# The row sums of a decoder kernel's last unit, its q copies, and the order of its tail

## The chip, the cores and the metric

The kernel runs on all 8 NeuronCores of one Trainium2 chip. A core has five engines with queues of their own, joined only by semaphores: TensorE (PE, with its weight loads as PEld), VectorE (DVE), ScalarE (ACT), GpSimd (POOL) and SyncE (SP), which issues most DMAs here. The metric is the device time in microseconds (us) of the slowest core.

## The reference, cut to what matters

A decoder layer over 32 sequences of 128 tokens with 128 channels: a gated linear recurrence ("mixer"), a cross attention of 16 heads of 8 channels that keeps only the 32 largest of 128 scores in each row, and a quantised feed-forward part, each followed by a layer norm.

```python
# attention
Q, K, V = queries @ Wq + bq, keys @ Wk + bk, values @ Wv + bv     # split in 16 heads
scores = einsum('bhqe,bhke->bhqk', Q, K) / sqrt(8)
top_vals, top_idx = top_k(scores, 32)            # the rest becomes -inf
A = softmax(sparse, axis=-1)
context = einsum('bhqk,bhke->bhqe', A, V) @ Wo + bo
x = layernorm(x + attention);  x = layernorm(x + ffn(x))
```

## The kernel before

Each core has 4 sequences. The mixer runs in three groups (sequence 0; sequence 1; sequences 2 and 3), the output part (rest of the attention, feed-forward, store) in three groups as well (f = 0: sequences 0 and 1; f = 1: sequence 2; f = 2, the last: sequence 3). The attention is cut in 32 units u of two heads each, 8 to a sequence. A unit passes through: `scores` (PE into PSUM), `scores_copy` (ACT to SBUF), four rounds of `top` on DVE (`max` finds 8 values, `match_replace` strikes them out; round r of unit u is `top.4u+r`), `gaps` and `falls` on POOL (score less the 32nd value, score less the largest), `turn_gaps` (PE transposes), `signs` (ACT), `rank` (PE), `barred` (ACT), `weigh` and `bar_rest` (PE, building the masked exponents in PSUM), `exps` (ACT, into prT) and `times_v` (PE).

The order of all of this is one list written out by hand, `ORDER` (lines 110 to 185), of entries `step.n`. Every engine walks the whole list and issues, in that order, what it has of each step; it then waits only by semaphores. So an entry that is moved changes its place in the queues of exactly those engines that have work in it. Nothing is planned at run time. The steps `warm`, `idle` and `pad` are filler matmuls.

What the change touches:

- `q_copy(g)` (line 1195, ACT) copies the projected q of group g from PSUM to qT, one quadrant of 32 partitions (4 heads, 2 units) at a time, with a bias, and counts `q_ready` after each. `scores(u)` (line 1680) waits for the quadrant of its unit. `weigh(0)`, `project_values(2)`, `on_turn(0)` and `hidden_bias(0)` wait for all four of a group, since they write its PSUM bank.
- Unit 31 has a path of its own: `last_exps` (ACT) makes the exponentials of all its scores, `probs_last` (line 990, DVE) masks them (`masked`, two operations, one for each head), takes the reciprocals of the row sums (`last_rden`) and scales (`pr`). The row sums come from ACT: `sum_of_top(31)` (line 1281) sums the exponentials of the 32 top values. Then `probs_turn.31`, `.32` (PE transposes), `exps.31`, `.32` (ACT copies), `times_v.31`, `.32` (PE), and the last norm and feed-forward of sequence 3.
- `carry_cum(1)` (line 947, DVE) is a scan over `seeds` (POOL); `carry(1)` (POOL, tiles ce and fin) waits for it, and stands in POOL's queue ahead of `gaps(2)`.
- `x_turn` (line 1597) and `xs_turn` (PE, line 1488): the first needs `idents_made` from POOL, the second `xs` from DVE. The chain that starts with `xs_turn` (xn, convolution, silu, `project_dt`, `dt_exp`) leads to unit 0.

Of the kernel before, what the change touches and what calls it, by code (L numbers as in the profile page):

```python
# [21 lines left out]
ALU = mybir.AluOpType  # L22
ACT = mybir.ActivationFunctionType
# [72 lines left out]
def head_masks():  # L96
# [14 lines left out]
    xs.0 setup_idents.0 squares.0 rms.0 setup.0 warm.0 x_turn.0 warm.1 xs_turn.0 xn.0 conv.0 warm.2 ctx_turn.0  # L111
# [8 lines left out]
    top.2 scores.1 conv.2 top.3 scores_copy.1 conv_sigmoid.1 top.4 gaps.0 conv_exp.2 silu.1 top.5 project_dt.1  # L120
    falls.0 scores.2 top.6 conv_cap.2 project_values.1 dt_exp.1 scores_copy.2 weigh.0 top.7 v_copy.1 dt_cap.1
    scores.3 k_copy_low.1 top.8 gaps.1 turn_gaps.0 project_gate.1 softplus.1 v_attn_copy.0 falls.1 top.9 signs.0
    rope.1 gate_exp.1 top.10 k_copy_high.1 pad.0 mixer_residual.1 rank.0 v_attn_copy.1 cum.1 scores_copy.3 vin.1
    barred.0 pad.1 scores.4 top.11 conv_sigmoid.2 cap_cum.1 bar_rest.0 top.12 ctx_turn.2 decay.1 exps.0
# [23 lines left out]
    top.61 rank.12 scores.16 times_v.9 top.62 times_v.10 barred.12 scores_copy.16 top.63 turn_gaps.13 inverse.0  # L148
    scores.17 top.64 signs.13 bar_rest.12 times_v.11 scores_copy.17 rank.13 top.65 falls.13 exps.12 scores.18
    barred.13 weigh.13 scores_copy.18 gaps.14 top.66 exps.13 bar_rest.13 falls.14 turn_gaps.14 top.67 scores.19  # L150
    top.68 signs.14 gaps.15 weigh.14 rank.14 barred.14 residual.1 top.69 times_v.12 falls.15 times_v.13
# [87 lines left out]
def decoder_kernel(nc, x, ctx, early, late, in_proj_w, weights, w1, w2, ffn_bias, out):  # L239
    with ExitStack() as es:  # L240
# [581 lines left out]
        def _(v):  # L822
# [220 lines left out]
        def _(a):  # L1043
# [383 lines left out]
            def copy_weights(_):  # L1427
# [13 lines left out]
                "q_copy": q_copy, "ctxT_copy": ctxT_copy, "k_copy_low": k_copy_low, "k_copy_high": k_copy_high,  # L1441
# [492 lines left out]
```

## Time and profile before

| | before |
|---|---|
| device time, median of 3 runs | 137.29 us (137.18 to 140.33) |
| the profiled execution's own time | 137.35 us |
| its span on the slowest core (core 5) | 135.6 us |
| spans of the eight cores | 134.0 to 135.6 us |
| busy: PE, DVE, ACT, POOL | 119.6, 117.2, 110.3, 87.9 us |

The span runs from the first to the last instruction of a core; the execution's own time holds what lies around it too. Busy time is the sum over an engine's instructions. Core 5 is the core whose trace is read, unless another is named.

### The profile page before, as it was taken

Reading aid. Unit: us, or ns where it says so; the run is one execution under the profiler, and the core shown is the slowest. Engines: PE = TensorE matmul, PEld = TensorE weight load, DVE = VectorE, ACT = ScalarE, POOL = GpSimd, SP = SyncE. Lnnn points to the kernel's source line nnn. Section 1 sums busy time; section 2 is a strip of 40 time slices with the busy share of each in tenths; the row PEclk is TensorE's granted clock in tenths of the full one; section 3 lists DMA queues with packets and bytes.
Section 4 is the critical chain, followed back from the end, with each engine's and each line's share of the span. In section 5 each row is a group of like instructions: output and inputs, shape, how many; then the busy total and the mean of one; then the engine's idle time right before and its main releaser. Section 6 shows DMA issues by size and latency. Waiting matters only on the chain.

```text
span 135.6 us, 3339 instructions; the slowest of 8 cores (134.0 to 135.6 us)
## 1 busy us (share of the span) xinstructions
PE 119.6 (88%) x847; PEld 93.2 (69%) x847; DVE 117.2 (86%) x696; ACT 110.3 (81%) x361; POOL 87.9 (65%) x180
## 2 busy tenths in 40 slices
PE   5799989989867999999689998899999888898990
PEld 3577667768654967887477876777768767767770
DVE  5439498998999999999999999999999999993342
ACT  4268988998779689888998489979898999998651
POOL 7987357897799397997896348723848584450410
PEclk9999999999999999999998699999999999999998
DMA  3892000000000000000000000000000000010001
GB/s 70 166 265 85 2 5 5 0 0 0 0 2 5 0 0 0 2 0 7 0 0 0 5 2 2 2 0 0 5 2 0 0 5 0 2 39 2 5 0 39
DMA packets 3069, 2.46 MB, mean 18 GB/s; under 512 B 229, under 2 KB 2794, under 8 KB 3050
## 3 DMA queue, kind: packets, MB, share of 16 engines
q1 hardware_dynamic: 2906, 2.18, 6.5%
q8 instruction: 7, 0.11, 0.3%
q14 instruction: 12, 0.10, 0.3%
q10 hardware_dynamic: 144, 0.07, 0.2%
HBM read 1.99 MB, written 0.26 MB: 17 GB/s over the span
## 4 chain that ended last, share of the span: by engine, by line
PE 40%; ACT 24%; POOL 15%; DVE 9%; issue 9%; ACTq 0%; POOLq 0%
PE ps_probsT L1464 12%; PE ps_rank L1464 6%; PE ps_scores L1464 6%; PE ps_ctx L1464 5%; DVE top L843 4%; DVE rest L863 3%; ACT qT L1047 3%; PE ps_rank L1702 3%; ACT barredT L1313 3%; PE ps_e L1464 3%; PE ps_d L1464 3%; ACT prT L1330 2%; POOL fall L784 2%; ACT signT L1304 2%; POOL convdiag L656 2%
## 5 line engine op out<-in xcount | busy, mean ns | idle before, releaser
L843 DVE MAX8 top<-rest 128x8 f32<-128x128 f32 x192 | 45.9, 282 | 0.0
L863 DVE MATCH_REPLACE8 rest<-top,rest 128x128 f32<-128x128 f32 x130 | 35.0, 278 | 0.0
L784 POOL TENSOR_TENSOR fall<-sc_sb,top 128x256 f32<-128x256 f32 x31 | 19.5, 631 | 8.6 <-PE ps_probsT L1464 7.2
L774 POOL TENSOR_TENSOR gap<-sc_sb,top 128x256 f32<-128x256 f32 x31 | 19.1, 616 | 5.2 <-DVE top L843 2.7
L1464 PE MATMUL ps_scores<-kmaskT,qT 128*128 128x256 f32 x62 | 20.1, 407 | 0.1
L1464 PE MATMUL ps_probsT<-ident_sb,fall 128*128 128x128 f32 x124 | 19.5, 281 | 0.0
L1313 ACT ACTIVATE barredT<-ps_rank,cst 128x256 bf16<-128x256 f32 x31 | 14.7, 474 | 3.9 <-PE ps_rank L1464 3.0
L1464 PEld LDWEIGHTS ps_probsT<-ident_sb,fall 128*128 128x128 f32 x124 | 16.9, 198 | 0.9 <-issue 0.5
L863 DVE MATCH_REPLACE8 rest<-top,sc_sb 128x128 f32<-128x128 f32 x64 | 17.2, 277 | 0.0
L1464 PEld LDWEIGHTS ps_ctx<-vaug,prT 128*128 128x128 f32 x120 | 15.4, 191 | 0.6 <-ACT prT L1330 0.2
L843 DVE MAX8 top<-sc_sb 128x8 f32<-128x128 f32 x64 | 15.1, 278 | 0.7 <-ACT sc_sb L1047 0.7
L1464 PE MATMUL ps_ctx<-vaug,prT 128*128 128x9 f32 x120 | 15.0, 244 | 0.0
L1464 PE MATMUL ps_probsT<-half,zeros 128*128 128x256 bf16 x56 | 12.4, 276 | 2.9 <-ACT prT L1330 2.1
L1330 ACT ACTIVATE prT<-ps_probsT 128x256 f32<-128x256 f32 x31 | 11.8, 380 | 3.7 <-PE ps_probsT L1464 3.5
L1306 ACT ACTIVATE nonzeroT<-signT 128x256 bf16<-128x256 bf16 x31 | 12.9, 417 | 1.0
L1702 PE MATMUL ps_rank<-ident_sb,gap 128*128 128x128 f32 x62 | 12.5, 284 | 1.3 <-ACT barredT L1313 1.2
L1047 ACT ACTIVATE sc_sb<-ps_scores 128x256 f32<-128x256 f32 x31 | 11.7, 377 | 1.6 <-PE ps_scores L1464 1.6
L1304 ACT ACTIVATE signT<-ps_rank 128x256 bf16<-128x256 f32 x31 | 11.9, 384 | 0.7 <-PE ps_rank L1702 0.7
L1464 PEld LDWEIGHTS ps_probsT<-half,zeros 128*128 128x128 bf16 x56 | 5.8, 105 | 7.4 <-issue 4.0
L1464 PEld LDWEIGHTS ps_scores<-kmaskT,qT 128*128 128x128 f32 x62 | 9.6, 195 | 1.4 <-issue 1.0
L863 DVE MATCH_VALUE_LOAD rest<-top,rest 128x8 f32 x130 | 10.3, 79 | 0.0
L1702 PEld LDWEIGHTS ps_rank<-ident_sb,gap 128*128 128x128 f32 x62 | 7.2, 145 | 3.8 <-issue 2.8
(334 smaller groups left out, 282.4 us busy)
## 6 DMA issues: line engine op xcount, KB each, us to landing
w_sb<-in_w SPq DMA_DIRECT2D x2, 256.0 KB
wts<-in_weights SPq DMA_DIRECT2D x2, 192.0 KB, 5.2
win_sb<-in_in_proj_w SPq DMA_DIRECT2D x1, 256.0 KB, 5.5
cst<-in_late SPq DMA_DIRECT2D x1, 204.5 KB, 5.5
x_sb<-in_x SPq DMA_DIRECT2D x1, 192.0 KB, 6.8
ctx_sb<-in_ctx SPq DMA_DIRECT2D x1, 192.0 KB, 7.1
out<-out_sb SPq DMA_DIRECT2D x1, 128.0 KB, 1.9
out<-out_sb SPq DMA_DIRECT2D x2, 64.0 KB, 1.6
```

What stands on the lines that cost most here:

```text
L656: st.done(g_.tensor_scalar(convdiag[:, j, :], ident, convw[:, j:j + 1], None, ALU.mult))
L774: g_.tensor_tensor(gap[:, u % MARKS, :, :], sc_sb[:, s, :, :], top[:, s, :, TOPK - 1:TOPK].broadcast_to([P, HG, S]), ALU.subtract)\
L784: g_.tensor_tensor(fall[:, u % MARKS, :, :], sc_sb[:, s, :, :], top[:, s, :, 0:1].broadcast_to([P, HG, S]), ALU.subtract)\
L843: ins = v.max(top[:, s, j, 8 * r:8 * r + 8], left(j))
L863: ins = v.match_replace(rest[:, u % RESTS, j, :], top[:, s, j, 8 * r:8 * r + 8], left(j), TAKEN)
L1047: return a.activation(out_, in_, ACT.Identity, bias=bias, scale=scale)
L1304: a.activation(signT[:, n, :], ps_rank[:, GAP_AT], ACT.Sign).then_inc(q["signs_made"], 1)
L1306: a.activation(nonzeroT[:, n, :], signT[:, n, :], ACT.Square).then_inc(q["nonzero_made"], 1)
L1313: a.activation(barredT[:, u % MARKS, :], ps_rank[:, RANK_AT], ACT.Relu, bias=rank_from)\
L1330: ins = a.activation(out_, in_, ACT.Exp, scale=SCALE)
L1464: return t.matmul(out_, lhsT, rhs, start=start, stop=stop)
L1702: ins = t.transpose(ps_rank[:, token(j)], gap[:, u % MARKS, j, :], ident)
```

## The change

`sum_of_top` now serves units 28 to 30 only. For unit 31 the row sum is the accumulated output of the masking operation itself, and `probs_last` waits for that operation, no longer for ACT. `q_copy` copies quadrant 0 only for groups 0 and 2 (all four for group 1), and the new step `q_rest` copies quadrants 1 to 3: for group 0 behind `scores_copy.1`, for group 2 behind `scores_copy.16`. In the list, `x_turn.0` goes behind `warm.1` and `xs_turn.0`; `carry_cum.1` goes behind `top.15` (and stays behind `carry.1` of the list, which is another engine's); `ffn_residual.1` and `hidden.1` (PE) and `xqT_copy.1` (ACT) go ahead of `on_turn.2` and `signs.30`; `barred.30`, `bar_rest.30` and `exps.30` go ahead of `oT_copy.2`, `attn_out.2` and `times_v.30`, and `times_v.30` goes between `probs_turn.31` and `probs_turn.32`.

```diff
--- before.py
+++ after.py
@@ the list ORDER, lines that only shift by the edits left out @@
-    xs.0 setup_idents.0 squares.0 rms.0 setup.0 warm.0 x_turn.0 warm.1 xs_turn.0 xn.0 conv.0 warm.2 ctx_turn.0
+    xs.0 setup_idents.0 squares.0 rms.0 setup.0 warm.0 warm.1 xs_turn.0 x_turn.0 xn.0 conv.0 warm.2 ctx_turn.0
...
-    top.2 scores.1 conv.2 top.3 scores_copy.1 conv_sigmoid.1 top.4 gaps.0 conv_exp.2 silu.1 top.5 project_dt.1
+    top.2 scores.1 conv.2 top.3 scores_copy.1 q_rest.0 conv_sigmoid.1 top.4 gaps.0 conv_exp.2 silu.1 top.5
...
-    signs.1 chunk_decay.1 project_kv.2 top.14 chunk_exps.1 k_copy_low.2 seed.1 scores.5 carry.1 carry_cum.1
-    project_dt.2 top.15 rank.1 top.16 barred.1 gaps.2 gate_sigmoid.1 top.17 idle.0 turn_gaps.2 falls.2 scores_copy.5
+    signs.1 chunk_decay.1 project_kv.2 top.14 chunk_exps.1 k_copy_low.2 seed.1 scores.5 carry.1 project_dt.2 top.15
+    carry_cum.1 rank.1 top.16 barred.1 gaps.2 gate_sigmoid.1 top.17 idle.0 turn_gaps.2 falls.2 scores_copy.5
...
-    top.61 rank.12 scores.16 times_v.9 top.62 times_v.10 barred.12 scores_copy.16 top.63 turn_gaps.13 inverse.0
+    top.61 rank.12 scores.16 times_v.9 top.62 times_v.10 barred.12 scores_copy.16 q_rest.2 top.63 turn_gaps.13
...
-    ctx_copy.3 top.126 hidden_bias.1 inverse.3 on_turn.2 signs.30 normalise.3 top.127 last_exps.31 rank.30 weigh.30
-    oT_copy.2 probs.31 xqT_copy.1 attn_out.2 barred.30 bar_rest.30 sum_of_top.31 ffn_residual.1 hidden.1 exps.30
-    times_v.30 h_round.1 probs_turn.31 probs_turn.32 exps.31 clip_hidden.1 exps.32 warm.10 times_v.31 times_v.32
-    hidden_bias.2 warm.11 xq_turn.2 attn_sum.2 attn_rstd.2 relu.1 x2.2 clip_x2.2 ffn_out.1 xqT_copy.2 out_sum.1
-    warm.12 hidden.2 ffn_residual.2 out_mean.1 clip_hidden.2 out_spread.1 out_rstd.1 out_offset.1 warm.13 ffn_out.2
-    out.1 out_sum.2 out_rstd.2 out.2
+    ctx_copy.3 top.126 hidden_bias.1 ffn_residual.1 hidden.1 inverse.3 xqT_copy.1 on_turn.2 signs.30 normalise.3
+    top.127 last_exps.31 rank.30 weigh.30 barred.30 oT_copy.2 probs.31 bar_rest.30 exps.30 h_round.1 clip_hidden.1
+    attn_out.2 probs_turn.31 times_v.30 probs_turn.32 exps.31 exps.32 warm.10 times_v.31 times_v.32 hidden_bias.2
+    warm.11 xq_turn.2 attn_sum.2 attn_rstd.2 relu.1 x2.2 clip_x2.2 ffn_out.1 xqT_copy.2 out_sum.1 warm.12 hidden.2
+    ffn_residual.2 out_mean.1 clip_hidden.2 out_spread.1 out_rstd.1 out_offset.1 warm.13 ffn_out.2 out.1 out_sum.2
+    out_rstd.2 out.2
...
@@ -996,8 +996,9 @@
                     else:
                         v.wait_ge(q["topk_done"], u + 1)
                     st.done(v.scalar_tensor_tensor(masked[:, j, :], rest[:, u % RESTS, j, :], TAKEN,
-                                                   ex[:, j, :], ALU.is_le, ALU.mult))
-                v.wait_ge(q["sums_ready"], UNITS - FOLDED)
+                                                   ex[:, j, :], ALU.is_le, ALU.mult,
+                                                   accum_out=sums[:, u - FOLDED, j:j + 1]))
+                st.wait()
                 st.done(v.reciprocal(last_rden[:, :], sums[:, u - FOLDED, :]))
                 for j in range(HG):
                     if j == 0:
@@ -1193,10 +1194,16 @@
                 copy(x1T[:, cols(which)], wide(TURN_BANK[g], which)).then_inc(m[g].sem("x1T_copied"), 1)
 
             def q_copy(g):
+                q_quadrants(g, range(QUADRANTS if g == 1 else 1))
+
+            def q_rest(g):
+                q_quadrants(g, range(1, QUADRANTS))
+
+            def q_quadrants(g, quadrants):
                 which = MIXER_GROUPS[g]
                 a.wait_ge(*m[g].at("qraw_ready"))
                 a.wait_ge(q["heads_made"], 2)
-                for n in range(QUADRANTS):
+                for n in quadrants:
                     rows = slice(32 * n, 32 * n + 32)
                     copy(qT[rows, part(which), n, :], seqs(Q_BANK[g], range(len(which)))[rows, :, :],
                          bias=bq_sb[rows, :]).then_inc(m[g].sem("q_ready"), 1)
@@ -1281,21 +1288,15 @@
             def sum_of_top(u):
 
                 n = u - FOLDED
-                if u < UNITS - 1:
-                    a.wait_ge(q["topk_done"], u + 1)
-                    a.wait_ge(q["negmax_ready"], n + 1)
+                a.wait_ge(q["topk_done"], u + 1)
+                a.wait_ge(q["negmax_ready"], n + 1)
                 for j in range(HG):
-                    if u == UNITS - 1:
-                        a.wait_ge(q["last_top_ready"], j + 1)
-                        a.wait_ge(q["negmax_ready"], n + 1)
                     ins = a.activation(top_exps[:, j, :], top[:, u % SLOTS, j, :], ACT.Exp,
                                        bias=negmax[:, u % SLOTS, j:j + 1], scale=SCALE,
                                        accum_out=sums[:, n, j:j + 1])
-                if u < UNITS - 1:
-                    st.done(ins)
-                    st.wait()
-                    ins = a.activation(log_sums[:, n, :], sums[:, n, :], ACT.Ln)
-                ins.then_inc(q["sums_ready"], 1)
+                st.done(ins)
+                st.wait()
+                a.activation(log_sums[:, n, :], sums[:, n, :], ACT.Ln).then_inc(q["sums_ready"], 1)
 
             def signs(u):
                 n = u % MARKS
```

## Rows read from the trace of the kernel before

**Rows 1.** All cores, core 0 of them: span and mean granted TensorE clock.

```profile
core 0: 134.2 us, clock 1.000
```

**Rows 2.** Chain of waits: shares of the span by engine.

```profile
PE 40%; ACT 24%; POOL 15%; DVE 9%; issue 9%; ACTq 0%; POOLq 0%
```

**Rows 3.** Stages: length; busy of PE, PEld, DVE, ACT, POOL; clock; DMA share; GB/s.

```profile
74.00:76.00 2.00, 2.00 (x10) 1.85 (x10) 2.00 (x13) 1.05 (x3) 0.76 (x3) 0.50 0.00 0
```

**Rows 4.** Order of time, ACT, core 0: start us, us, instruction [idle before].

```profile
77.12 0.38 ACT L1330 ACTIVATE prT<-ps_probsT 128x256 f32<-128x256 f32 x1 [0.17 <-PE ps_probsT L1464]
...
118.69 0.38 ACT L1330 ACTIVATE prT<-ps_probsT 128x256 f32<-128x256 f32 x1
```

**Rows 5.** Order of time, ACT, core 5: the same two exps.

```profile
78.49 0.38 ACT L1330 ACTIVATE prT<-ps_probsT 128x256 f32<-128x256 f32 x1 [0.17 <-PE ps_probsT L1464]
...
120.06 0.38 ACT L1330 ACTIVATE prT<-ps_probsT 128x256 f32<-128x256 f32 x1
```

**Rows 6.** Order of time in the head: x_turn on PE, the key copies on ACT.

```profile
4.37 0.77 PE L1464 MATMUL ps_c<-ident,x_sb 128*128 128x128 f32 x2 [1.43 <-POOLq L635]
...
9.15 0.81 ACT L1047 ACTIVATE kmaskT<-ps_ctx,bkmask,vec 128x128 f32<-128x128 f32 x2 [0.35 <-POOL bkmask L641]
```

**Rows 7.** Order of time, ACT: q_copy.0, scores_copy.1, scores_copy.2.

```profile
19.14 1.52 ACT L1047 ACTIVATE qT<-ps_probsT,vec 32x128 f32<-32x128 f32 x4
20.68 0.38 ACT L1047 ACTIVATE sc_sb<-ps_scores 128x256 f32<-128x256 f32 x1
...
23.28 0.38 ACT L1047 ACTIVATE sc_sb<-ps_scores 128x256 f32<-128x256 f32 x1
```

**Rows 8.** Order of time, PE: scores.1 and project_dt.1.

```profile
19.61 0.66 PE L1464 MATMUL ps_scores<-kmaskT,qT 128*128 128x256 f32 x2
...
22.32 0.49 PE L1464 MATMUL ps_c<-xc,win_sb 128*128 128x128 f32 x2 [0.33 <-POOL xc L507]
```

**Rows 9.** Order of time, DVE: the first top round of units 1 and 2.

```profile
21.10 0.49 DVE L843 MAX8 top<-sc_sb 128x8 f32<-128x128 f32 x2 [0.46 <-ACT sc_sb L1047]
...
24.22 0.28 DVE L843 MAX8 top<-sc_sb 128x8 f32<-128x128 f32 x1
```

**Rows 10.** Order of time, POOL: silu.1, gaps.1 and gaps.2.

```profile
21.82 0.45 POOL L507 TENSOR_TENSOR xc<-z,zs 128x128 f32<-128x128 f32 x1 [0.48 <-ACT zs L1055]
...
24.39 0.62 POOL L774 TENSOR_TENSOR gap<-sc_sb,top 128x256 f32<-128x256 f32 x1 [0.25 <-DVE top L843]
...
32.52 0.61 POOL L774 TENSOR_TENSOR gap<-sc_sb,top 128x256 f32<-128x256 f32 x1
```

**Rows 11.** Order of time, DVE: carry_cum.1.

```profile
31.51 0.17 DVE L930 TENSOR_TENSOR_SCAN carr<-fade,seeds 128x4 f32<-128x4 f32 x1 [0.68 <-POOL seeds L566]
```

**Rows 12.** Order of time, ACT: q_copy.2 and scores_copy.18.

```profile
68.84 1.93 ACT L1047 ACTIVATE qT<-ps_d,vec 32x256 f32<-32x256 f32 x4
...
74.01 0.38 ACT L1047 ACTIVATE sc_sb<-ps_scores 128x256 f32<-128x256 f32 x1 [0.40 <-PE ps_scores L1464]
```

**Rows 13.** Order of time, PE: scores.16.

```profile
69.39 0.67 PE L1464 MATMUL ps_scores<-kmaskT,qT 128*128 128x256 f32 x2
```

**Rows 14.** Order of time, DVE: the first top round of unit 16.

```profile
71.58 0.49 DVE L843 MAX8 top<-sc_sb 128x8 f32<-128x128 f32 x2 [0.21 <-ACT sc_sb L1047]
```

**Rows 15.** Waits of DVE over the span: us in total, times, longest.

```profile
DVE last_rden L1001 <- ACT top_exps L1291: 0.9, 1, 0.9
```

**Rows 16.** Order of time in the tail, PE: on_turn.2, bar_rest.30, times_v.30.

```profile
122.42 0.32 PE L1787 MATMUL ps_d<-ident_sb,on 128*96 128x128 f32 x1 [0.61 <-POOL on L791]
...
124.32 0.27 PE L1464 MATMUL ps_probsT<-barredT,bar 128*128 128x256 bf16 x1
...
125.14 0.66 PE L1464 MATMUL ps_e<-vwo,prT 128*128 128x128 f32 x4
```

**Rows 17.** Order of time in the tail, ACT: exps.30 and exps.32.

```profile
124.63 0.39 ACT L1330 ACTIVATE prT<-ps_probsT 128x256 f32<-128x256 f32 x1
...
126.12 0.27 ACT L1047 ACTIVATE prT<-ps_scores 128x128 f32<-128x128 f32 x1
```

More of the change, by code:

```diff
@@ L119 @@
     x1_turn.0 xs_turn.2 conv_cap.1 x1T_copy.0 xn.2 top.1 project_q.0 project_kv.1 q_copy.0 clip_xn.2 project_v.0
-    top.2 scores.1 conv.2 top.3 scores_copy.1 conv_sigmoid.1 top.4 gaps.0 conv_exp.2 silu.1 top.5 project_dt.1
[L121 to L124, printed above, removed]
+    top.2 scores.1 conv.2 top.3 scores_copy.1 q_rest.0 conv_sigmoid.1 top.4 gaps.0 conv_exp.2 silu.1 top.5
+    project_dt.1 falls.0 scores.2 top.6 conv_cap.2 project_values.1 dt_exp.1 scores_copy.2 weigh.0 top.7 v_copy.1
+    dt_cap.1 scores.3 k_copy_low.1 top.8 gaps.1 turn_gaps.0 project_gate.1 softplus.1 v_attn_copy.0 falls.1 top.9
+    signs.0 rope.1 gate_exp.1 top.10 k_copy_high.1 pad.0 mixer_residual.1 rank.0 v_attn_copy.1 cum.1 scores_copy.3
+    vin.1 barred.0 pad.1 scores.4 top.11 conv_sigmoid.2 cap_cum.1 bar_rest.0 top.12 ctx_turn.2 decay.1 exps.0
     scores_copy.4 silu.2 weigh.1 top.13 decays.1 ctxT_copy.2 turn_gaps.1 gate_cap.1 times_v.0 chunk_cum.1 state.1
-    signs.1 chunk_decay.1 project_kv.2 top.14 chunk_exps.1 k_copy_low.2 seed.1 scores.5 carry.1 carry_cum.1
-    project_dt.2 top.15 rank.1 top.16 barred.1 gaps.2 gate_sigmoid.1 top.17 idle.0 turn_gaps.2 falls.2 scores_copy.5
+    signs.1 chunk_decay.1 project_kv.2 top.14 chunk_exps.1 k_copy_low.2 seed.1 scores.5 carry.1 project_dt.2 top.15
+    carry_cum.1 rank.1 top.16 barred.1 gaps.2 gate_sigmoid.1 top.17 idle.0 turn_gaps.2 falls.2 scores_copy.5
     bar_rest.1 signs.2 mix.1 top.18 scores.6 gaps.3 exps.1 falls.3 top.19 mx_copy.1 scores_copy.6 weigh.2 top.20
@@ L147 @@
     scores_copy.15 bar_rest.11 turn_gaps.12 x1T_copy.2 top.59 exps.11 project_q.2 top.60 signs.12 weigh.12 q_copy.2
-    top.61 rank.12 scores.16 times_v.9 top.62 times_v.10 barred.12 scores_copy.16 top.63 turn_gaps.13 inverse.0
-    scores.17 top.64 signs.13 bar_rest.12 times_v.11 scores_copy.17 rank.13 top.65 falls.13 exps.12 scores.18
-    barred.13 weigh.13 scores_copy.18 gaps.14 top.66 exps.13 bar_rest.13 falls.14 turn_gaps.14 top.67 scores.19
-    top.68 signs.14 gaps.15 weigh.14 rank.14 barred.14 residual.1 top.69 times_v.12 falls.15 times_v.13
+    top.61 rank.12 scores.16 times_v.9 top.62 times_v.10 barred.12 scores_copy.16 q_rest.2 top.63 turn_gaps.13
+    inverse.0 scores.17 top.64 signs.13 bar_rest.12 times_v.11 scores_copy.17 rank.13 top.65 falls.13 exps.12
+    scores.18 barred.13 weigh.13 scores_copy.18 gaps.14 top.66 exps.13 bar_rest.13 falls.14 turn_gaps.14 top.67
+    scores.19 top.68 signs.14 gaps.15 weigh.14 rank.14 barred.14 residual.1 top.69 times_v.12 falls.15 times_v.13
     scores_copy.19 top.70 gaps.16 bar_rest.14 exps.14 turn_gaps.15 scores.20 falls.16 signs.15 weigh.15 top.71
@@ L1440, in _ @@
                 "mixer_spread": mixer_spread, "mixer_rstd": mixer_rstd, "x1": x1_apply, "x1T_copy": x1T_copy,
-                "q_copy": q_copy, "ctxT_copy": ctxT_copy, "k_copy_low": k_copy_low, "k_copy_high": k_copy_high,
+                "q_copy": q_copy, "q_rest": q_rest, "ctxT_copy": ctxT_copy, "k_copy_low": k_copy_low, "k_copy_high": k_copy_high,
                 "v_attn_copy": v_attn_copy,
```

## The prediction, made before the changed kernel was run

> **What bounds the kernel.** I read the spans of the cores first, then the chain of waits, the stages, and last each engine in order of time. VectorE (DVE) is busy 117.2 of 135.6 us, so it looks like the bound. The chain that ended last says otherwise: only 9% of it is DVE, 79% is TensorE (PE), ScalarE (ACT) and GpSimd (POOL), that is, the queue of rank and weight steps that runs some microseconds behind DVE [rows 2]. The cores confirm it. Core 5 ran at half the clock at 74 to 76 us [rows 3]; core 0 never did, and ended 1.4 us earlier, at 134.2 [rows 1]. Behind the drop core 5's exps is 1.37 us behind core 0's (78.49 against 77.12) and 41 us later still 1.37 (120.06 against 118.69) [rows 4, 5]. A queue with slack would have caught up. So, from 77 us at least, what delays PE or ACT by some tenths is paid at the end, while DVE's waits cost only as far as this queue waits for DVE. Edits are judged by that.
>
> The profiled execution took 137.35 us, its span 135.6 and 1.75 around it; it lies 0.06 above the median, 137.29. The sum is made against 137.35.
>
> **Head.** Now x_turn waits for POOL's identities until 4.37 us and holds back warm.1 and xs_turn.0 behind it for its own 0.77 us at most [rows 6]. Moved back, xs_turn can go when xs is there, and the convolution chain is up to 0.5 us earlier. But dt_exp stands behind the key copies in ACT's queue, and they start at 9.15 us on POOL's bkmask, whose queue the edit doesn't touch [rows 6]. I take 0; the bounds are -0.1 and 0. If bkmask came earlier the cover would be gone and up to 0.5 us gained. Of x_turn itself, only the copy of xT waits, with over a microsecond to spare.
>
> **q_copy.0.** Four copies take 1.52 us, 0.38 each, and scores_copy.1 stands behind them: 20.68 us [rows 7]. Scores.1 is done at 19.61 + 0.66 = 20.27 [rows 8]. With one copy ahead, scores_copy.1 starts at 20.31 and DVE starts unit 1 at 20.73, not 21.10: 0.37 of its 0.46 us wait gone [rows 9]. What is late next: ACT idles from 19.5 to 20.3, and that time isn't given back. The three copies follow from 20.70, conv_sigmoid.1 starts behind them 0.77 us later than now, and POOL's silu.1, which already waits for it, moves from 21.82 to 22.59 [rows 10]. Then project_dt.1 starts at 23.09 in place of 22.32 [rows 8], scores.2 behind it in PE's queue ends at 24.02, and scores_copy.2 starts 0.77 late, at 24.05 [rows 7]. DVE, ready for unit 2 at 20.73 + 3.12 = 23.85 (3.12 is the step between the two units now), waits until the copy is done, 24.47, against 24.22 now [rows 9]: the stall has moved, and grown by 0.25. On POOL the 0.77 loses the 0.25 of idle ahead of gaps.1 [rows 10]; the remaining 0.5 us runs through rope, vin, seeds and carry to gaps.2, 32.52 now and about 33.05 after. turn_gaps.2, signs.2, exps.1 and weigh.2 hang on that one by one. Bounds for what reaches the end: 0, if idle between 33 and 70 us takes it up, and +0.77. I take +0.5, what is left at 33 us, since PE and ACT issue in order and their fillers don't shrink.
>
> **carry_cum.1.** DVE waits 0.68 us for the seeds [rows 11]. With top.15 (0.39 us between starts) ahead, that much of it is filled with work. POOL's carry.1 waits for the scan, and gaps.2 behind it; but seeds come later than DVE gets through top.15, so POOL loses nothing; it would lose up to 0.39 if seeds were early. Gain at the end 0, since the queue isn't released by DVE there; bounds -0.4 and +0.4. With the loss at unit 2 DVE starts unit 4 within 0.2 us of today.
>
> **q_copy.2.** Four copies, 1.93 us, 0.48 each [rows 12]; DVE waits 0.21 us for scores_copy.16 behind them, which ends at 71.5 [rows 14]. That wait goes. But scores.16 ends at 69.39 + 0.67 = 70.06 [rows 13], so ACT, with one copy and barred.12 done, idles some tenths, copies the scores until 70.5 and the three quadrants until 70.5 + 3 x 0.48 = 71.9: what stands behind (inverse.0, signs.13) starts some 0.5 us later than now. scores_copy.18 waits 0.40 us for PE today [rows 12], which takes up part; I take +0.2, bounds -0.2 (DVE's wait, if it counted) and +0.5.
>
> **The row sums.** DVE waits 0.9 us for ACT's two sums [rows 15]; that goes, and with it ACT's work for them, ahead of exps.30. The accumulated output on DVE has no row. Its bounds are 0 and, for the two together, 0.9, no more than the wait it replaces; I take 0.2. What is late next is on PE: probs_turn.31 needs exps.30 (PSUM bank), and exps.30 starts at 124.63, right at the end of bar_rest.30, 124.32 + 0.27 [rows 16, 17]. So ACT's removed sums weren't what held it.
>
> **Tail order.** hidden.1 and ffn_residual.1, which lie between bar_rest.30 and times_v.30 today (0.8 us at most) [rows 16], go ahead of on_turn.2. That uses PE's 0.61 us of idle there [rows 16], but they wait for xqT_copy.1, which comes late in that idle time, so on_turn.2 starts some 0.5 us later than 122.42 [rows 16]. attn_out.2 leaves the way of bar_rest.30, worth about as much. So bar_rest.30 stays within 0.1 us and exps.30 ends at 124.65 + 0.39 = 125.04. Then probs_turn.31 goes at 125.1, times_v.30 behind it (0.66 long [rows 16], 0.5 until the next can start), probs_turn.32 at 125.7, and exps.32 at about 126.0, against 126.12 [rows 17]; times_v.32 alone stands behind it, not two. I take -0.2; bounds 0 and -0.9 (the whole wait of DVE).
>
> **Sum.** 0 + 0.5 + 0 + 0.2 + 0 - 0.2 = +0.5: 137.35 + 0.5 = 137.85 us, 0.4% over the median.
>
> **The rivals.**
> - **A, the forecast:** the shifted copies delay the queue by more than the tail gives back. Its own bounds are 137.35 + 0.5 + 0.2 - 0.9 = 137.15 and 137.35 + 0.77 + 0.5 = 138.6. For it: the wait of silu.1 for zs and the lag that stays 1.37 us. Against it: the lag is shown only behind 77 us; between 33 and 70 the trace has no such comparison. 0.50.
> - **B, the delay is taken up before 77 us:** only the tail counts, 137.35 - 0.2 = 137.15. 0.17.
> - **C, DVE is the bound after all** and each edit does what it removes: -0.37 - 0.39 - 0.21 - 0.2 = -1.2, 136.2 us. For it: DVE's busy time, 117.2 us, just under PE's 119.6 with fillers. Against: scores.2 behind project_dt.1 in PE's queue. 0.12.
> - **D, slower through the clock.** PE's idle ahead of project_dt.1 grows from 0.33 us [rows 8] to about 1.1 us, at 22 us, and the waits around 72 us grow slightly. If PE's clock falls to 1.2 GHz there, it decides from the point where the slowest core has one drop more than today: that drop's price is core 5's lag, 1.4, so 137.85 + 1.4 = 139.25. Two drops more would be 140.6. 0.12, of which 0.03 for the second.
> - **E, the drop at 74 us no longer happens:** 137.85 - 1.4 = 136.45. 0.07.
> - **F, the accumulated sum or the reordered waits don't do what they say** (a serial wait in their place on DVE): up to 0.9 back, 138.7. 0.02.
>
> On D: only two of eight cores had the drop at 74 us with the same instructions. The Trainium skill ("TensorE: Matmul & The Clock Gate", § What's actually happening) says that the low clock is the default, released by activity, and that the monitor doesn't restart with a kernel; that speaks against a change that adds idle to PE, and by it every such idle is a draw anew in each core, the slowest of which counts. Taken as certain, it would make the time 139.25.
>
> **How the numbers follow.** The prediction is A's, 137.85. The range reaches from C, 136.2, to the upper bound of A, 138.6; it leaves out D and F and a little of A, some 0.17. A alone: 137.15 to 138.6. About 2% (2.7 us: under 134.5, over 140.0) is what a measurement of this kernel tells from no change. Nothing here gives 2.8 us; faster 0.01. Slower by over 2% needs the two drops of D: 0.03. Within: 0.96.
>
> **What would show it.** ACT: one qT copy, idle until about 20.3, then sc_sb, then three. POOL: xc near 22.6, gaps.2 near 33.05; if gaps.2 stays at 32.5, the step on q_copy.0 is wrong. DVE: top waits of about 0.1 at unit 1 and 0.6 at unit 2, none at unit 16; a wait of some 0.4 for seeds, one round later. Core 0 without a drop: its exps 0.5 to 0.8 us later at 118.7; if they are as early as now, B; if earlier, C. Tail: no wait of DVE's last_rden, probs_turn.31 released by exps.30. If the clock rows show more or fewer drops, D or E, and the rest is to be read on cores without one.

## The result and the profile after

The changed kernel takes 138.76 us (median of 6 runs, 138.49 to 142.05), the kernel before 137.24 us beside it (6 runs, 136.49 to 140.33). The ratio of the undisturbed runs is 1.012, interval 1.009 to 1.015: slower by 1.2%. The prediction was 137.85 with a range of 136.2 to 138.6, so the time lies 0.16 us above the range. In some runs one die runs slower as a whole, whatever the kernel; these runs are left out of every ratio and count below.

The profiled execution took 138.49 us, its slowest core is core 6. Busy times have hardly moved (119.6, 117.2, 110.3 and 87.9 us before), the span has, and more cores stand below 0.99 of the clock: four, where two did before. The head of the profile page and the chain by engine, then three rows of the cores (span, mean granted clock):

```profile
span 136.8 us, 3337 instructions; the slowest of 8 cores (135.1 to 136.8 us)
PE 119.6 (87%) x847; PEld 93.6 (68%) x847; DVE 117.2 (86%) x698; ACT 110.2 (81%) x357; POOL 87.8 (64%) x180
...
PE 55%; ACT 26%; issue 7%; POOL 4%; DMA 4%; DVE 1%; SPq 1%; ACTq 0%; POOLq 0%
```

```profile
core 3: 136.6 us, clock 0.983
core 4: 135.5 us, clock 1.000
...
core 6: 136.8 us, clock 0.985
```

DVE's share of the chain fell from 9% [rows 2] to 1%, and PE and ACT carry it almost alone. The steps are read on core 4, which kept its clock, with the loss of the clock read apart. Cores start at different times, so instants are counted from the first qT copy of the same core. That copy starts at 19.38 on core 0 of before and at 19.68 on core 4 of after. Core 0 of before and core 4 of after, ACT in order of time (start, duration, instruction, [idle before]):

```profile
19.38 1.52 ACT L1047 ACTIVATE qT<-ps_probsT,vec 32x128 f32<-32x128 f32 x4
```

```profile
19.68 0.36 ACT L1048 ACTIVATE qT<-ps_probsT,vec 32x128 f32<-32x128 f32 x1
...
78.49 0.38 ACT L1331 ACTIVATE prT<-ps_probsT 128x256 f32<-128x256 f32 x1 [0.17 <-PE ps_probsT L1465]
...
120.02 0.38 ACT L1331 ACTIVATE prT<-ps_probsT 128x256 f32<-128x256 f32 x1
```

The same two exps of before are in [rows 4], at 77.12 and 118.69. Their lag behind the first copy was 57.74 and 99.31 us; it is now 58.81 and 100.34. So a core that keeps its clock is 1.07 and 1.03 us late at these points, against the +0.7 forecast there. One number per kernel sums this up, **the span minus the start of the first qT copy**, over the eight cores of each profile. The spans are known to 0.1 us, so an entry is good to 0.05. A mean clock of 0.994 to 0.999 comes from a fall in the last 3 us, behind PE's last matmul, which costs nothing (core 1 of before, 0.995, has 114.81); such cores count as having kept the clock. The last column counts runs, for before those beside all the experiments together.

| kernel | cores that kept the clock | cores below 0.99 | undisturbed runs with such a core |
|---|---|---|---|
| before | 114.81 to 114.92 | 116.43, 116.46 | 41 of 71 |
| after | 115.82 to 115.96 | 117.07 to 117.44 | 5 of 5 |
| q0_only | 115.36 to 115.43 | 117.00 | 7 of 12 |
| q2_only | 115.55, 115.58 | 116.65 to 117.10 | 7 of 7 |
| tail_only | 114.75 to 114.84 | 116.34, 116.39 | 6 of 11 |
| sum_only | 114.80 to 114.89 | 116.19 to 116.39 | 7 of 10 |
| head_carry | 114.80 to 114.88 | 116.52 | 7 of 11 |
| no_q | 114.75 to 114.92 | none | 6 of 12 |
| after_fill | 115.79 to 116.02 | none | 0 of 12 |
| before_fill | 114.79 to 114.92 | none | 2 of 11 |
| q0_late | 114.67 to 114.74 | none | 6 of 10 |
| late_fill | 114.61 to 114.78 | 116.08 | 4 of 11 |
| combo | 114.56 to 114.67 | none | 0 of 8 |
| q2_late | 115.78, 115.87 | 117.08 to 117.50 | 2 of 2 |

The low cores of the table fell at 72.8 to 75.4 us, with two exceptions: core 3 of sum_only and core 0 of late_fill fell at 120.8. Core 0 of late_fill (length; busy of PE, PEld, DVE, ACT, POOL; granted clock; DMA share; GB/s):

```profile
120.00:122.00 2.00, 1.48 (x8) 1.14 (x8) 2.00 (x14) 1.97 (x8) 0.35 (x1) 0.69 0.00 0
122.00:124.00 2.00, 2.00 (x11) 1.93 (x11) 0.71 (x4) 0.94 (x5) 0.00 (x0) 0.50 0.02 4
```

So the last column mixes two places. The runs without a kept trace don't tell which of them it was.

### The profile page after: what moved, and what is told of

Its sections match the earlier page's. It is cut to its first block, busy times and chain, and to the rows that moved or that the text cites. A ratio compares the mean times of both kernels' runs of the same rounds, so it can differ in the third digit from the quotient of the medians.

```text
span 136.8 us, 3337 instructions; the slowest of 8 cores (135.1 to 136.8 us)
## 1 busy us (share of the span) xinstructions
PE 119.6 (87%) x847; PEld 93.6 (68%) x847; DVE 117.2 (86%) x698; ACT 110.2 (81%) x357; POOL 87.8 (64%) x180
## 4 chain that ended last, share of the span: by engine, by line
PE 55%; ACT 26%; issue 7%; POOL 4%; DMA 4%; DVE 1%; SPq 1%; ACTq 0%; POOLq 0%
PE ps_probsT L1465 15%; PE ps_scores L1465 10%; PE ps_ctx L1465 7%; PE ps_rank L1465 7%; PE ps_d L1465 5%; DMA wts<-in_weights 4%; PE ps_rank L1703 4%; ACT qT L1048 3%; PE ps_e L1465 3%; ACT prT L1331 2%; ACT barredT L1314 2%; ACT junk L1072 2%; ACT signT L1305 2%; PE ps_c L1465 2%; ACT nonzeroT L1307 2%
## 5 line engine op out<-in xcount | busy, mean ns | idle before, releaser
L843 DVE MAX8 top<-rest 128x8 f32<-128x128 f32 x192 | 45.9, 282 | 0.0
L863 DVE MATCH_REPLACE8 rest<-top,rest 128x128 f32<-128x128 f32 x130 | 35.0, 278 | 0.0
L784 POOL TENSOR_TENSOR fall<-sc_sb,top 128x256 f32<-128x256 f32 x31 | 19.0, 616 | 10.7 <-PE ps_probsT L1465 10.7
L863 DVE MATCH_REPLACE8 rest<-top,sc_sb 128x128 f32<-128x128 f32 x64 | 17.2, 278 | 0.0
L843 DVE MAX8 top<-sc_sb 128x8 f32<-128x128 f32 x64 | 15.1, 279 | 0.6 <-ACT sc_sb L1048 0.5
L863 DVE MATCH_VALUE_LOAD rest<-top,rest 128x8 f32 x130 | 10.3, 80 | 0.0
```

The costliest lines, as they stand in the source:

```text
L784: g_.tensor_tensor(fall[:, u % MARKS, :, :], sc_sb[:, s, :, :], top[:, s, :, 0:1].broadcast_to([P, HG, S]), ALU.subtract)\
L843: ins = v.max(top[:, s, j, 8 * r:8 * r + 8], left(j))
L863: ins = v.match_replace(rest[:, u % RESTS, j, :], top[:, s, j, 8 * r:8 * r + 8], left(j), TAKEN)
```

## The experiments

The theory after the result: both split query copies delay the queue of PE and ACT for good, and the second one leaves PE idle ahead of rank.13, after which more cores fall to the low clock. The main rival: only one thing went wrong, either the clock or one of the copies, and the rest is as forecast.

### One part at a time

**q0_only**: only q_copy.0 is split.

```
-    top.2 scores.1 conv.2 top.3 scores_copy.1 conv_sigmoid.1
+    top.2 scores.1 conv.2 top.3 scores_copy.1 q_rest.0 conv_sigmoid.1
```

> The kernel before with one edit: q_copy.0 copies quadrant 0 only, quadrants 1 to 3 behind scores_copy.1. Theory 1 (the rank queue on ACT and PE pays what ACT idles before scores_copy.1): every exps from unit 1 on is 0.47 us later against the first q copy, on cores with and without a clock drop, time +0.5 (about 137.7), DVE's wait moves from unit 1 to unit 2. Theory 2 (DVE is the bound): DVE's waits shrink or stay, time 0 to -0.4. Theory 3 (only the clock costs): lag 0 on cores without a drop, time changes only by the number of cores with one, 0 or +1.4.

Measured: 137.7 us, ratio 1.0054 (1.0029 to 1.0079). Exps of units 1 to 29 start 0.47 to 0.53 us later than before (medians over the cores that kept the clock, as in all lags of this section). The term of +0.5 holds, and no later idle takes it up.

**q2_only**: only q_copy.2 is split.

```
-    ... barred.12 scores_copy.16 top.63 turn_gaps.13
+    ... barred.12 scores_copy.16 q_rest.2 top.63 turn_gaps.13
```

> The kernel before with one edit: q_copy.2 copies quadrant 0 only, quadrants 1 to 3 behind scores_copy.16. Theory 1: exps up to unit 11 unchanged against the first q copy, from unit 12 or 13 on 0.60 us later, until unit 29; DVE's wait of 0.21 us at unit 16 gone and without worth; time +0.6 on cores without a drop. Theory 2 (DVE is the bound): -0.2. Theory 3 (clock): PE idles about 1 us in one piece ahead of rank.13 instead of 0.56 ahead of turn_gaps.13; if that alone makes the drop at 74 us more frequent, it shows in 3 to 5 cores in place of 2, and the slowest core pays 1.5 more only where no core had it before.

Measured: 138.09 us, ratio 1.0091 (1.0058 to 1.0123), six of eight cores of the profile below 0.99. Exps up to unit 11 start as before, from unit 12 on 0.61 to 0.66 us later. This split alone makes the larger part of the loss, by the later queue and by the clock at once.

**tail_only** (row sums and tail order), **sum_only** (row sums, sum_of_top.31 taken out and nothing moved), **head_carry** (x_turn.0 and carry_cum.1 moved) and **no_q** (everything but the two splits):

```
-    ... oT_copy.2 probs.31 xqT_copy.1 attn_out.2 barred.30 bar_rest.30 sum_of_top.31 ffn_residual.1 hidden.1 exps.30
+    ... oT_copy.2 probs.31 xqT_copy.1 attn_out.2 barred.30 bar_rest.30 ffn_residual.1 hidden.1 exps.30
```

(the diff of sum_only; the other three are parts of the change's own diff).

> The kernel before with the row sums of unit 31 from the masking operation and the new tail order, nothing else. Theory 1 (exps.30 is held by PE, not by ACT's sums): last_rden's wait of 0.9 us goes, exps.30 within 0.1 us of before against exps.29, exps.32 to the last norm 0.1 shorter, time -0.1 (0 to -0.2). Rival (the sums were on the path): -0.6 to -0.9.

> The row sums of unit 31 from the masking operation, in the order of before (sum_of_top.31 taken out, nothing else moved). Theory: two short VectorE instructions more (0.08 to 0.09 us each) and two ScalarE sums fewer, both beside other work: no change, 0.998 to 1.002, and the lag of every exponential up to exps.31 as before. Rival (the sums were a gain of 0.2 us or more that the moved tail took back): the last norms start 0.2 us sooner than in the kernel before.

> The kernel before with x_turn.0 behind xs_turn.0 and carry_cum.1 behind top.15, nothing else. Theory 1: xnp starts 0.55 us earlier on cores where x arrives early, but dte stays behind the key copies (0.7 us behind their start) and the first q copy stays; DVE's wait for the seeds falls from 0.7 to 0.3; exps unchanged against the first q copy, time 0 (-0.1 to +0.1). Theory 2 (DVE is the bound): -0.4 from the carry alone. Rival for the head: the keys' bias mask comes 0.1 us or more later on GpSimd, since DVE's silu now runs beside it, and the time is +0.1 to +0.2.

> The changed kernel with both q copies whole again (all four quadrants ahead of the scores); head, carry, row sums and tail order stay changed. Theory 1: exps from unit 1 to 29 as before the change against the first q copy (lag 0, not 1.07 us), time before minus 0.1, 137.1, that is 1.5 us under the changed kernel less what its more frequent drops cost (at least 1.0 under). Theory 3 (only the clock costs): as many cores with a drop as the changed kernel and 138 or more.

Measured: 137.18, 137.28, 137.14 and 136.97 us, ratios 0.999 (0.9956 to 1.0025), 1.002 (0.9983 to 1.0057), 1.0006 (0.9974 to 1.0039) and 1.0003 (0.9971 to 1.0036). By the table sum_only and head_carry are worth nothing, and tail_only and no_q about 0.05 us, which is as much as the table can resolve. Without the splits the change is neutral within 0.4%.

### The clock

**after_fill**: the changed kernel with eight filler matmuls between times_v.11 and rank.13. **before_fill**: the kernel before with five fillers ahead of turn_gaps.13, where PE idles 0.56 us.

```
-    scores.17 top.64 signs.13 bar_rest.12 times_v.11 scores_copy.17 rank.13
+    scores.17 top.64 signs.13 bar_rest.12 times_v.11 idle.13 scores_copy.17 rank.13
```

> The changed kernel with 8 filler matmuls (the kernel's own idle step, about 0.86 us) on PE between times_v.11 and rank.13, where PE now waits about 0.9 us for signs.13. If PE's idle there makes the clock drop, no core shows one at 74 us, the slowest core is at the level of cores without a drop, and the time falls by 1.2 to 1.5 us, to about 137.4, with the lag of 1.07 us in exps unchanged. If the drop comes from what lies ahead of it (the idle at 64 us and the matmuls of 9 columns), as many cores show it as now and the time stays within 0.2 of 138.8.

> The kernel before with 5 filler matmuls (about 0.54 us) on PE between times_v.10 and turn_gaps.13, where PE waits 0.56 us for barred.12. If that idle makes the drop on two of eight cores, none shows one and the time falls to 136.0 (137.3 - 1.4 + up to 0.1), better than both kernels. If not, 137.2 to 137.4.

Measured: after_fill 137.29 us, ratio 1.0032 (1.0009 to 1.0054), with no core below 0.99 in 12 runs (five of five runs without the fillers had some); its exps stay 1.07 to 1.11 us late from unit 12 on. That is 1.47 us below the changed kernel by the medians, and 0.9% or 1.2 us by the two ratios (1.012 against 1.0032). Before_fill 136.49 us, ratio 0.9978 (0.995 to 1.0006), two of 11 runs with such a core. The expectation had 136.0 and none: the gain is smaller, and by the ratio it is not clear of zero. PE in order of time on core 4, first of after, then of after_fill:

```profile
72.48 0.51 PE L1465 MATMUL ps_ctx<-vaug,prT 128*128 128x9 f32 x4
73.89 0.28 PE L1465 MATMUL ps_rank<-signT,by_sign 128*128 128x256 bf16 x1 [0.90 <-ACT signT L1305]
74.34 0.28 PE L1465 MATMUL ps_rank<-nonzeroT,by_nonzero 128*128 128x256 bf16 x1 [0.17 <-ACT nonzeroT L1307]
74.70 0.67 PE L1465 MATMUL ps_scores<-kmaskT,qT 128*128 128x256 f32 x2
```

```profile
72.14 0.51 PE L1464 MATMUL ps_ctx<-vaug,prT 128*128 128x9 f32 x4
72.50 1.03 PE L1464 MATMUL ps_ctx<-half 128*128 128x256 bf16 x8
73.56 0.28 PE L1464 MATMUL ps_rank<-signT,by_sign 128*128 128x256 bf16 x1
```

The 0.90 us of idle are filled with work that nobody needs, and rank.13 comes no sooner: it follows times_v.11 by 1.41 us without fillers and by 1.42 with them. What the fillers gave back is the clock alone. Stages of core 1 of after, which fell, and of core 4 of after_fill (length; busy of PE, PEld, DVE, ACT, POOL; granted clock; DMA share; GB/s):

```profile
72.00:74.00 2.00, 0.93 (x8) 0.57 (x6) 2.00 (x15) 1.89 (x7) 1.99 (x4) 0.98 0.00 0
74.00:76.00 2.00, 1.98 (x7) 1.48 (x7) 2.00 (x14) 1.06 (x4) 0.00 (x0) 0.50 0.00 0
```

```profile
72.00:74.00 2.00, 1.82 (x15) 1.25 (x13) 2.00 (x14) 1.86 (x7) 2.00 (x5) 1.00 0.00 0
74.00:76.00 2.00, 1.92 (x13) 1.55 (x13) 2.00 (x15) 1.51 (x5) 0.33 (x2) 1.00 0.00 0
```

PE busy for 0.93 of 2 us, then half the clock (1.2 GHz); with fillers 1.82 of 2 us, and 1.00 (2.4 GHz). But all eight cores of after have that idle (0.90 or 0.91 us), and four of them kept the clock. Nor is it the longest idle, or the emptiest stretch: the same core 1 was as idle twice before, and kept 1.00, and PE waits 1.15 us ahead of 66.72 on core 4 (the row below; the other cores have the same wait), behind which every core of every profile here keeps its clock until 72.8 us at least.

```profile
22.00:24.00 2.00, 0.89 (x7) 0.82 (x7) 1.96 (x13) 1.65 (x5) 1.29 (x3) 1.00 0.00 0
38.00:40.00 2.00, 0.86 (x9) 0.52 (x7) 2.00 (x15) 1.91 (x8) 1.83 (x4) 1.00 0.02 4
```

```profile
66.72 0.27 PE L1465 MATMUL ps_probsT<-half,zeros 128*128 128x256 bf16 x1 [1.15 <-ACT prT L1331]
```

So taking away the idle ahead of rank.13 takes away the falls: that is shown. Why this idle brings them and a longer one at 66 us does not, and why it struck those four cores, stays open.

### Where the rest of a copy goes

**q0_late**: the kernel before with q_copy.0 split, the rest behind conv_sigmoid.1 (zl, zs) instead of ahead of it.

```
-    scores_copy.1 conv_sigmoid.1 top.4
+    scores_copy.1 conv_sigmoid.1 q_rest.0 top.4
```

> The kernel before with q_copy.0 split, but quadrants 1 to 3 behind conv_sigmoid.1, not ahead of it. Theory 1 (it is conv_sigmoid.1 behind the copies, and through it POOL's silu.1 and project_dt.1, that cost 0.47): silu.1 starts about 0.4 us earlier than before the change, and exps lag by -0.2 to +0.25 us, clearly less than 0.47. Rival (any idle of ACT ahead of scores_copy.1 is paid, wherever the copies go): lag 0.4 to 0.5 again.

Measured: 137.12 us, ratio 0.9987 (0.9956 to 1.0017), so no change that the time can tell; the exps of units 1 to 29 start 0.16 to 0.21 us sooner than before, 0.7 sooner than with the rest ahead of zl. ACT of q0_late, core 0, and POOL's silu.1 there:

```profile
20.29 0.38 ACT L1046 ACTIVATE sc_sb<-ps_scores 128x256 f32<-128x256 f32 x1 [0.81 <-PE ps_scores L1469]
20.57 0.30 ACT L1052 ACTIVATE zl<-zm 128x128 f32<-128x128 f32 x1
20.90 0.31 ACT L1054 ACTIVATE zs<-zl 128x128 f32<-128x128 f32 x1
21.23 1.13 ACT L1046 ACTIVATE qT<-ps_probsT,vec 32x128 f32<-32x128 f32 x3
```

```profile
21.29 0.46 POOL L506 TENSOR_TENSOR xc<-z,zs 128x128 f32<-128x128 f32 x1
```

The split itself is no loss, its place was: the three copies stood ahead of the two short operations that POOL and then PE wait for. At 21.29 - 19.12 = 2.17 us behind the first copy silu.1 comes sooner than before (2.68 by [rows 7, 10]) and waits for nobody.

**q2_late**: the same idea on q_copy.2, the rest behind signs.13.

```
-    scores.17 top.64 signs.13 bar_rest.12 times_v.11
+    scores.17 top.64 signs.13 q_rest.2 bar_rest.12 times_v.11
```

> The kernel before with q_copy.2 split, but its rest (three quadrants) behind signs.13 instead of ahead of scores 17's copy. Theory (the split cost 0.6 us because signs.13 came 0.6 us later, and rank.13 and then scores.18 stand behind it on TensorE): signs.13 is now not later, but scores 17 on TensorE stands ahead of rank.13 and needs the second quadrant, so it waits for the rest and holds rank.13: what is saved ahead of signs.13 is lost again, and exps.13 on start 0.6 to 1.2 us later than in the kernel before; median 138 to 138.8 us, most runs with cores below 0.99. Rival (the delay came from signs.13 alone and a wait of TensorE for scores 17 is absorbed): exps.13 on start within 0.2 us of the kernel before, 137.0 to 137.4 us.

Measured: 140.22 us, ratio 1.0237 (1.0143 to 1.033), but the ratio rests on two runs (138.96 and 139.43), so its size is rough. The lag is firmer: exps from unit 12 on start 0.90 to 0.94 us late on the two cores of the profile that kept the clock. PE, core 7:

```profile
74.00 0.67 PE L1469 MATMUL ps_scores<-kmaskT,qT 128*128 128x256 f32 x2 [1.69 <-ACT sc_sb L1046]
```

In this order rank.13 is ahead of that wait and no longer late. The wait has moved to PE's next scores, whose PSUM comes free only when ACT, busy with three copies, has copied the scores before: 1.69 us. Neither of the two places tried has room for 1.45 us of ACT work. The expectation had the lag right (0.6 to 1.2), and the place wrong: it named scores 17.

### A version that beats both

**late_fill**: q0_late and the five fillers on the kernel before. **combo**: the same with head, carry, tail and row sums of the change; q_copy.2 stays whole.

```
-    top.61 rank.12 scores.16 times_v.9 top.62 times_v.10 barred.12 scores_copy.16
+    top.61 rank.12 scores.16 times_v.9 top.62 times_v.10 idle.13 barred.12 scores_copy.16
...
-    scores_copy.1 conv_sigmoid.1 top.4
+    scores_copy.1 conv_sigmoid.1 q_rest.0 top.4
```

> The kernel before with q_copy.0 split (its rest behind conv_sigmoid.1) and the five filler matmuls, nothing else. Theory: 0.2 us below the fillers alone (136.45 us in runs with no core below 0.99 of the clock), so 136.25 us, and beside the kernel with all cheap parts it tells what head, carry, tail and sums are worth together: 0.05 us or nothing. Rival: head, carry and tail do carry a gain that runs with and without a clock drop hid, and this one is 0.2 us or more above the combined one.

> The parts that were not dear, put together: the changed order at the head, carry_cum.1, the tail and the row sums of unit 31 from the masking operation; q_copy.2 left whole; q_copy.0 split, but its rest behind conv_sigmoid.1 instead of ahead of it; and five filler matmuls ahead of turn_gaps.13. Theory (delays in the order of issue add up to the end and the last per cent is set by how many cores drop their clock at 74 us): the exponentials of units 1 to 29 start 0.2 us sooner than in the kernel before, the tail gives back about 0.05 us more, and with the fillers most runs have no core below 0.99 of the granted clock: median 136.2 us, ratio 0.992, and no more than 3 of 12 runs with such a core. Rival (what decides the last norms is the chain through VectorE and ScalarE in the last units, and an earlier start is lost there): exponentials 0.2 us sooner, but 136.4 to 136.5 us, as with the fillers alone.

Measured: late_fill 136.42 us, ratio 0.9965 (0.9937 to 0.9993); combo 136.12 us, ratio 0.9948 (0.9923 to 0.9974), no core below 0.99 in any of its 8 runs. Combo is 0.5% faster than the kernel before by the ratio, where 0.992 was expected, and 1.7% faster than the changed one by the two ratios (0.9948 against 1.012). What head, carry, tail and sums add to late_fill is within the spread: in runs without a core below 0.99 it is 136.12 against 136.24. But the one low core of late_fill's profile fell at 120.8, in the tail. Over the kernels with fillers, 6 of 22 runs with the tail of before have a low core (before_fill, late_fill), and 0 of 20 with the new tail (after_fill, combo). That the new tail order removes the fall at 120.8 is thus likely, and not shown: no run tests it alone. The profile of combo, chain by engine:

```profile
PE 35%; DVE 29%; ACT 19%; issue 8%; POOL 4%; DMA 2%; POOLq 0%; ACTq 0%
```

DVE is on the chain for 29% of it, where it had 1% in the changed kernel. That is not the work of the shorter queue, as the page of before_fill, whose queue is that of before, shows the same:

```profile
PE 29%; DVE 29%; ACT 17%; POOL 11%; issue 8%; DMA 4%; SPq 1%; POOLq 0%; ACTq 0%
```

On core 0 of before, which kept its clock, DVE's two lines (L863 and L843) have 14.0% and 13.8% too, and from 71.8 to 109.3 us the chain is DVE's rounds and nearly nothing else. Where the queue is neither split nor at half the clock, it and DVE run about level there. So the next gain probably has to come from both; no run here shortens DVE's work to test it.

## Why the prediction was wrong

**What bounds the kernel.** Right for delays of the queue: the lag of q0_only is there at unit 1 and at unit 29, that of q2_only from unit 12 to 29, and neither is caught up. Rival B is out, and so is C: the waits that the change takes from DVE brought nothing. But the 9% of DVE was read on core 5, whose queue had just lost 1.4 us at half the clock. On a core that kept the clock it is 28%, and the queue has next to no lead or lag against DVE from 72 to 109 us: the lag of q0_only shrinks there by 0.03 us only, from 0.50 to 0.47. The same delay counts in full either way, since it comes on top of a tie.

**q_copy.0, +0.5.** Right, step by step. On core 6 of after (first copy 19.36):

```profile
20.52 0.38 ACT L1048 ACTIVATE sc_sb<-ps_scores 128x256 f32<-128x256 f32 x1 [0.81 <-PE ps_scores L1465]
20.93 1.13 ACT L1048 ACTIVATE qT<-ps_probsT,vec 32x128 f32<-32x128 f32 x3
```

```profile
22.81 0.45 POOL L507 TENSOR_TENSOR xc<-z,zs 128x128 f32<-128x128 f32 x1 [1.25 <-ACT zs L1056]
...
33.22 0.61 POOL L774 TENSOR_TENSOR gap<-sc_sb,top 128x256 f32<-128x256 f32 x1
```

```profile
24.69 0.49 DVE L843 MAX8 top<-sc_sb 128x8 f32<-128x128 f32 x2 [0.55 <-ACT sc_sb L1048]
```

Less the 0.22 by which this core starts later than the one of the prediction, silu.1 is at 22.59 (forecast 22.59), unit 2 on DVE at 24.47 (24.47) and gaps.2 at 33.00 (33.05). The wait of DVE moved from unit 1 to unit 2 and grew.

**q_copy.2, +0.2: the step that failed.** It measured +0.6 (0.63 alone in the exps, 0.70 at the end; 0.6 of the 1.07 in the change). The forecast had signs.13 "some 0.5 us later", which it is (0.61), and then took part of it off because scores_copy.18 waits 0.40 us for PE [rows 12]. Two things were wrong with that. The 0.40 was read on core 5, at a time when PE ran at half its clock there ([rows 3], 74 to 76 us); on core 6 of before, which kept its clock, it is 0.21. And it is no slack: scores.18 stands behind rank.13 in PE's queue, and rank.13 waits for signs.13, so both sides of the wait move together. Core 6 of before and core 4 of after, ACT:

```profile
71.84 0.38 ACT L1304 ACTIVATE signT<-ps_rank 128x256 bf16<-128x256 f32 x1
...
73.80 0.38 ACT L1047 ACTIVATE sc_sb<-ps_scores 128x256 f32<-128x256 f32 x1 [0.21 <-PE ps_scores L1464]
```

```profile
71.07 0.38 ACT L1048 ACTIVATE sc_sb<-ps_scores 128x256 f32<-128x256 f32 x1
71.48 1.45 ACT L1048 ACTIVATE qT<-ps_d,vec 32x256 f32<-32x256 f32 x3
72.95 0.23 ACT L1347 ACTIVATE log_den<-ctxo 128x16 f32<-128x16 f32 x1
...
73.45 0.38 ACT L1305 ACTIVATE signT<-ps_rank 128x256 bf16<-128x256 f32 x1
...
75.41 0.38 ACT L1048 ACTIVATE sc_sb<-ps_scores 128x256 f32<-128x256 f32 x1 [0.21 <-PE ps_scores L1465]
```

From signT to scores_copy.18 it is 1.96 us before and 1.96 after, with the same wait of 0.21 in it. Counted from the first copies (19.15 and 19.68) signT moved from 52.69 to 53.77, by 1.08: 0.47 of q_copy.0 and 0.61 of this split.

**The clock: the step left out of the sum.** The sum has no term for it, and it cost about 0.6 us (below). Rival D named the mechanism and gave it 0.12, but mainly at the wrong place. It looked at project_dt.1 at 22 us, where PE's idle grew to 1.11 us as said and no core fell, and called the waits around 72 us slightly grown. They did not grow slightly: PE's wait of 0.56 us ahead of turn_gaps.13 became one of 0.90 ahead of rank.13, with 0.17 more behind it, since rank.13 takes the whole delay of signs.13. Without the change 0.87 of eight cores fell on average (71 undisturbed runs), after it 4.4 (5 runs), and 4.0 in q2_only alone. Its price on one core, 1.37 by [rows 4, 5], was a little low, as core 5 of before starts its copies 0.24 sooner than core 0 (19.14 against 19.38): from first copy to end it is 1.6 us before (116.45 less 114.85) and 1.2 to 1.5 after. The cost to the median is smaller, since some core fell in most runs already. Core 6 of before idled as follows:

```profile
71.40 0.41 PE L1702 MATMUL ps_rank<-ident_sb,gap 128*128 128x128 f32 x2 [0.56 <-ACT barredT L1313]
```

Equal idles brought a fall on some cores and not on others, from 3 to 6 of eight in the five runs of after. The Trainium skill ("TensorE: Matmul & The Clock Gate", § What's actually happening) says that the monitor's window runs free and does not reset when the kernel starts. The runs agree with that as far as this, that the same kernel came out differently core by core and run by run. That every added idle is such a draw, as the prediction took from it, they do not bear out: the new 1.11 us at 22 us brought no fall.

**The sum of the loss.** 137.27 us is the median of the runs of before with a fallen core, 136.37 of those without. The changed kernel without any (after_fill) takes 137.29: +0.92 for the queue, where the exps say 1.03 to 1.11. From there to 138.76 the clock adds 1.47, where it added 0.90 before: +0.57. Together 1.49 over 137.27. The queue alone would have given 137.27 + 0.92 = 138.19, still inside the range; it took both failed steps to leave it. With four or five fallen cores instead of one, one of them is more likely also a core that started late (first copies are at 19.17 to 20.44 in the profile of after). The spans fit that: the fallen cores of before end at 135.2 to 135.7 us in all its runs, those of after at 136.2 to 137.2, and the slowest of each run at 136.8 to 137.2. It is still an explanation from the spread and not tested by a run.

**Tail, -0.2.** It measured -0.05 (tail_only 114.75 to 114.84 against 114.81 to 114.92, no_q the same). The mis-sized term is PE's part. On core 6 of after, PE and DVE in the tail:

```profile
126.45 0.30 PE L1748 MATMUL ps_probsT<-ident_sb,pr 128*128 128x128 f32 x1 [0.34 <-ACT prT L1331]
126.59 0.61 PE L1465 MATMUL ps_e<-vwo,prT 128*128 128x128 f32 x4
127.03 0.27 PE L1748 MATMUL ps_scores<-ident_sb,pr 128*128 128x128 f32 x1
127.14 0.49 PE L1465 MATMUL ps_rank<-half 128*128 128x256 bf16 x3
127.47 0.69 PE L1465 MATMUL ps_e<-vwo,prT 128*128 128x128 f32 x4
```

```profile
124.83 0.29 DVE L998 SCALAR_TENSOR_TENSOR masked<-rest,ex 128x128 f32<-128x128 f32 x1 [3.00 <-ACT ex L1320]
125.05 0.09 DVE L998 DVE_READ_ACCUMULATOR masked<-rest,ex 128x1 f32 x1
125.05 0.29 DVE L998 SCALAR_TENSOR_TENSOR masked<-rest,ex 128x128 f32<-128x128 f32 x1
125.26 0.08 DVE L998 DVE_READ_ACCUMULATOR masked<-rest,ex 128x1 f32 x1
125.38 0.17 DVE L1002 RECIPROCAL last_rden<-sums 128x2 f32<-128x2 f32 x1
...
128.20 0.30 DVE L954 BATCH_NORM_STATS2 bst<-ps_e 128x6 f32<-128x128 f32 x1 [2.13 <-PE ps_e L1465]
```

Exps.32 follows exps.30 by 1.42 us (before 1.49, forecast 1.35), and the fillers and both of times_v.31 and 32 still stand behind it, not one, since times_v.31 is issued behind the fillers. DVE's wait for the sums is gone, as said, and its wait for ps_e has grown from 1.60 to 2.13 us: the freed time became idle time one step later. Its wait for ex has grown too, from 1.43 to 3.00 us, as DVE is not late and the queue is.

**Row sums, head, carry, all 0.** Right in the time. last_rden waits no more; the accumulated output adds two short instructions of 0.08 and 0.09 us and about 0.05 us in all (0.55 from the first masked to the reciprocal, before 0.50 without its wait), where 0.2 was taken. Two rows stand for each masking operation, SCALAR_TENSOR_TENSOR and DVE_READ_ACCUMULATOR. The Trainium skill ("VectorE: DVE Perf Modes", § Two Vector instructions with no wait between them) counts an operation with an accumulator output as two instructions, and the rows agree. DVE's wait for the seeds fell from 0.68 [rows 11] to 0.28 (forecast: some 0.4), and was worth nothing.

## What to carry to other kernels

When a block of copies is split so that its consumer starts sooner, look at who stands behind the part put off, not at the wait it removes: with the rest of the same split ahead of two short operations the queue came 0.5 us later, with the rest behind them 0.2 us sooner (the latter too little to show in the time). A wait counts as slack only if its two sides are held by different things: follow the releaser's own queue one step back, and read the wait, and the chain, on a core that kept its clock. Filler matmuls in an idle of PE cost nothing here when they ended before its next real work. In the changed kernel they gave back more than any reordering did (1.2 us by the ratios, 1.5 by the medians); in the kernel before they gave 0.2% by the ratio, which is not clear of zero. Which idle to fill is found from the row where the clock fell, not from the length of the idles.

## What the hardware showed that was not expected

- With a wait of PE of 0.90 us (and 0.17 more) at 72 to 74 us the granted clock went to 0.50 in 4.4 of 8 cores on average; with 0.56 us it was 0.87 of 8 (falls at 120.8 us counted in), and with 1.69 us (q2_late) it was six of eight in the profile, and one core of its other run stood at 0.975, where a fallen core otherwise has 0.982 to 0.986.
- Waits of 1.11 us at 23 us and of 1.15 us at 40 and 66 us brought no fall on any core of the profile of after.
- The loss of 1.2 to 1.6 us by a fall at 73 to 75 us stays to the end of the kernel, 60 us later, on every core that had it.
